# Reordering the first transfers of a macaron block over two DMA queues

**Profile.** How to read it: one execution, slowest core, us unless ns; L and a number is a source line. 1 busy time by engine, 2 the same in 40 slices (tenths; PEclk the granted TensorE clock), 3 DMA queues, 4 the chain that set the end, 5 groups by cost and what they waited for, 6 DMA issues and landing times.

```text
span 252.6 us, 4360 instructions
## 1 busy us (share of the span) xinstructions
PE 218.9 (87%) x1327; PEld 149.0 (59%) x1327; DVE 200.3 (79%) x567; ACT 124.5 (49%) x192; POOL 128.4 (51%) x145
## 2 busy tenths in 40 slices
PE   4959299999992689999999999999869899999940
PEld 1514199999991244334334345447535699999930
DVE  3958558999997685998999989997667479999840
ACT  2500144445340374999999989734400445454200
POOL 8372677345554001176998988204003777355460
PEclk9997779999998589999999999999967999999995
DMA  6799833201111500000000000001540333111110
GB/s 174 209 367 376 310 106 103 66 21 36 42 34 43 166 0 3 0 0 0 0 0 3 0 0 0 3 3 48 149 137 12 97 101 106 38 37 34 43 41 3
DMA packets 19350, 18.38 MB, mean 73 GB/s; under 512 B 2944, under 2 KB 16512, under 8 KB 19200
## 3 DMA queue, kind: packets, MB, share of 16 engines
q1 hardware_dynamic: 16768, 11.80, 15.0%
q0 software_dynamic: 2560, 6.30, 8.1%
HBM read 11.80 MB, written 6.29 MB: 72 GB/s over the span
## 4 chain that ended last, share of the span: by engine, by line
PE 67%; SPq 7%; DMA 7%; DVE 6%; issue 5%; POOL 2%; ACT 2%; POOLq 0%; DVEq 0%; ACTq 0%
PE p_a L868 9%; PE p_b L868 8%; PE p_y L877 7%; PE p_m L877 6%; PE p_y L985 6%; PE p_x L985 5%; PE p_b L924 5%; PE p_b L794 5%; DMA rows<-pairs,tok_i 3%; PE p_a L917 3%; SPq L362 3%; POOL out_x L446 2%; SPq L348 2%; PE p_c L937 2%; DMA pairs<-xr 2%
## 5 line engine op out<-in xcount | busy, mean ns | idle before, releaser
L614 ACT COPY w_now<-w_sb 128x644 f32 x46 | 33.4, 731 | 25.1 <-DVE rows L1241 12.6
L440 POOL DMA_INDIRECT rows<-pairs,tok_i x32 | 32.5, 1014 | 16.9 <-issue 9.1
L794 PE MATMUL p_b<-ones_b 128*128 128x512 bf16 x101 | 31.8, 482 | 10.4 <-DMA xr<-x_rows 6.6
L1232 DVE TENSOR_SCALAR hT<-p_a,w_now 128x128 f32<-128x128 f32 x96 | 27.0, 344 | 11.0 <-PE p_a L868 10.4
L794 PEld LDWEIGHTS p_b<-ones_b 128*128 128x128 bf16 x101 | 11.6, 120 | 26.5 <-issue 14.1
L868 PE MATMUL p_a<-imb,w_now 128*128 x192 | 26.9, 284 | 0.1
L877 PE MATMUL p_y<-w_sb,hT 128*128 x192 | 25.6, 277 | 0.9 <-DVE hT L1232 0.9
L1232 DVE TENSOR_SCALAR hT<-p_b,w_now 128x128 f32<-128x128 f32 x88 | 24.8, 344 | 1.2 <-PE p_b L868 0.6
L868 PEld LDWEIGHTS p_a<-imb,w_now 128*128 128x128 f32 x192 | 24.1, 197 | 1.0 <-issue 0.6
L446 POOL DMA_INDIRECT x_rows<-rows,tok_i x16 | 15.8, 984 | 17.5 <-DVE rows L1249 17.2
L868 PE MATMUL p_b<-imb,w_now 128*128 x176 | 24.2, 282 | 0.0
(11 more groups left out here) (250 smaller groups left out, 410.4 us busy)
## 6 DMA issues: line engine op xcount, KB each, us to landing
w_sb<-in_w SPq DMA_DIRECT2D x2, 2048.0 KB, 8.9
pairs<-xn SPq DMA_DIRECT2D x8, 256.0 KB, 4.0
pairs<-xr SPq DMA_DIRECT2D x8, 256.0 KB, 4.3
xr<-in_x SPq DMA_DIRECT2D x4, 256.0 KB, 3.5
xr<-x_rows SPq DMA_DIRECT2D x4, 256.0 KB, 3.7
cw_sb<-in_conv_w SPq DMA_DIRECT2D x1, 512.0 KB, 4.4
w_sb<-in_b SPq DMA_DIRECT2D x1, 512.0 KB, 9.1
rows<-pairs,tok_i POOLq DMA_INDIRECT x32, 2.8
```

Of the source, the lines that this page charges most:

```text
L440: g_.indirect_dma_start(out=rows[:, b, :, :].rearrange("p i d -> p (i d)"), out_offset=None, in_=pairs[:, :], in_offset=bass.IndirectOffse ...
L614: nc.scalar.copy(w1_now[:, i % 3, :], w1_sb[:, bass.ds(e, 1), :].rearrange("p a h -> p (a h)")).then_inc(w1_ready, 1)
L794: mm(p_b[:, :], ones_b[:, :], ones, start=True, stop=True)
L1232: last = ts(hT[:, i % 2, P * j:P * (j + 1)], p_h[i % 2][:, P * j:P * (j + 1)], w1_now[:, i % 3, HID + j:HID + j + 1], 0.0, ALU.add, ALU.max)
```

**Starting point.**

| | before |
|---|---|
| median of 3 runs | 252.94 us (252.74 to 254.66) |
| profiled execution, its own time / span | 254.35 us / 252.6 us |
| PE busy | 218.9 us (87%) |
| DVE busy | 200.3 us (79%) |
| ACT busy | 124.5 us (49%) |
| POOL busy | 128.4 us (51%) |
| q1, the hardware DMA queue | 16768 packets, 11.80 MB, 15.0% of 16 engines |
| mean granted clock of TensorE | 0.935 |

**Reference program.**

```python
x = x + 0.5 * ffn(layernorm(x))      # 8 experts of 512 hidden units, top 1 by the gate
x = x + attn(layernorm(x))           # projection, conv of 4 taps, phases, cumsum, heads
x = x + 0.5 * ffn(layernorm(x))

def ffn(x):
    top1 = argmax(x @ gate_w.T + gate_b)
    for e in range(8):
        y = relu(x @ w1[e].T + b1[e]) @ w2[e].T + b2[e]
        out = out + where(top1 == e, y, 0)

def attn(x):
    z = causal_conv4(x @ in_proj_w, conv_w) + conv_b
    x_val, gate, s = z[:, :128], silu(z[:, 128:256]), z[:, 256:]
    p = exp(clip(scale * s)) * time_weight
    num = cumsum(p * poly(x_val) * [cos, sin](x_val * theta)); den = cumsum(p)
    return (rms(num / den) * norm_scale @ [W_re, W_im]) * gate @ out_proj_w
```

**Change tried.** The loads of x are split over SyncE's queue (groups 0 and 2) and ScalarE's (groups 1 and 3). The small loads and b1 move to ScalarE's queue. On SyncE's queue follow the stores of x, half of w1, the stores of xn, the other half of w1, w2 and the b2 broadcast; the conv weights are loaded once the fourth gather has landed, and multiplied by VectorE after the first expert stage. The reloads are split over both queues like x. In the second stage, x of a group is stored ahead of its xn.

```diff
--- before.py
+++ after.py
@@ -214,6 +214,8 @@
         s_x = [sem(f"s_x{g}") for g in range(NG)]
         s_gate = sem("s_gate")
         s_small = sem("s_small")
+        s_cw = sem("s_cw")
+        s_b1 = sem("s_b1")
         s_w1 = sem("s_w1")
         s_w2 = sem("s_w2")
         s_b = sem("s_b")
@@ -302,7 +304,7 @@
         dve_step = sem("dve_step")
         pool_step = sem("pool_step")
         reduced = lambda c: (0, M, M + 2, 2 * M + 2, 3 * M + 2)[c + 1]
-        N_SMALL = 10 * 16
+        N_SMALL = 9 * 16
 
         def numbers(engine, table, i, top):
             _, values = nc.values_load_multi_w_load_instructions(
@@ -332,43 +334,43 @@
         def _(sp):
             x_v = x.rearrange("(n p) d -> p n d", p=P)
             x1_v = x1_rows.rearrange("(n p) d -> p n d", p=P)
-            for g in range(NG):
+            for g in (0, 2):
                 sp.dma_start(xr[:, GT * g:GT * (g + 1), :], x_v[:, GT * g:GT * (g + 1), :]).then_inc(s_x[g], 16)
             sp.wait_ge(ones_ready, 2)
             sp.dma_start(gw_sb[:, 0:E], gate_w).then_inc(s_gate, 16)
             sp.dma_start(gb_sb[:, :], gate_b.broadcast_to([P, E])).then_inc(s_gate, 16)
-            for dst, src in ((inw_sb[:, :], in_w),
-                             (cw_sb[:, :, :].rearrange("p a b -> p (a b)"), conv_w.broadcast_to([P, CK * 2 * D])),
-                             (cbv_sb[:, 0:1], conv_b[:, 0:D].rearrange("a p -> p a")),
-                             (cbv_sb[:, 1:2], conv_b[:, D:2 * D].rearrange("a p -> p a")),
-                             (th_sb[:, :], theta), (sp_sb[:, :], score_par),
-                             (dl_sb[:, :], deriv.broadcast_to([P, 3])),
-                             (ns_sb[:, :, :], norm_scale), (wri_sb[:, :, :, :], w_reim),
-                             (ow_sb[:, :], out_w)):
-                sp.dma_start(dst, src).then_inc(s_small, 16)
-            sp.dma_start(w1_sb[:, :, 0:HID], w1).then_inc(s_w1, 16)
-            sp.dma_start(b1_sb[:, :, :], b1).then_inc(s_b, 16)
+            def store_x(f, g):
+
+                t = slice(GT * g, GT * (g + 1))
+                if f == 0:
+                    sp.wait_ge(s_x[g], 16)
+                else:
+                    sp.wait_ge(x_ready, g + 1)
+                sp.dma_start(pairs_v[:, t, 1, :], xr[:, t, :]).then_inc(s_pairs, 16)
+
+            def store_xn(f, g):
+
+                t = slice(GT * g, GT * (g + 1))
+                xn_waits(sp, 2 * NG * f + g, GT - 1)
+                sp.dma_start(pairs_v[:, t, 0, :], xn[:, t, :]).then_inc(s_pairs, 16)
+
+            for g in range(NG):
+                store_x(0, g)
+            sp.dma_start(w1_sb[:, 0:E // 2, 0:HID], w1[:, 0:E // 2, :]).then_inc(s_w1, 16)
+            for g in range(NG):
+                store_xn(0, g)
+            sp.dma_start(w1_sb[:, E // 2:E, 0:HID], w1[:, E // 2:E, :]).then_inc(s_w1, 16)
+            sp.dma_start(w2_sb[:, :, :, :], w2).then_inc(s_w2, 16)
             sp.dma_start(w1_sb[:, :, HID + HC:WID], b2.rearrange("a (e d) -> a e d", e=E).broadcast_to([P, E, D])).then_inc(s_b, 16)
-
-            def store_pairs(f):
-                for g in range(NG):
-                    t = slice(GT * g, GT * (g + 1))
-                    if f == 0:
-                        sp.wait_ge(s_x[g], 16)
-                        xn_waits(sp, g, GT - 1)
-                    else:
-                        sp.wait_ge(x_ready, g + 1)
-                        xn_waits(sp, 2 * NG + g, GT - 1)
-                    sp.dma_start(pairs_v[:, t, 0, :], xn[:, t, :]).then_inc(s_pairs, 16)
-                    sp.dma_start(pairs_v[:, t, 1, :], xr[:, t, :]).then_inc(s_pairs, 16)
-
-            store_pairs(0)
-            sp.dma_start(w2_sb[:, :, :, :], w2).then_inc(s_w2, 16)
+            sp.wait_ge(s_rows[NG - 1], 16)
+            sp.dma_start(cw_sb[:, :, :].rearrange("p a b -> p (a b)"), conv_w.broadcast_to([P, CK * 2 * D])).then_inc(s_cw, 16)
             sp.wait_ge(s_scat, 16 * NT)
-            for g in range(NG):
+            for g in (0, 2):
                 t = slice(GT * g, GT * (g + 1))
                 sp.dma_start(xr[:, t, :], x1_v[:, t, :]).then_inc(s_x1[g], 16)
-            store_pairs(1)
+            for g in range(NG):
+                store_x(1, g)
+                store_xn(1, g)
 
         @block.gpsimd
         def _(pool):
@@ -503,7 +505,7 @@
                                      ALU.subtract, ALU.mult).then_inc(xnp_ready, 1)
 
             token_blocks(0)
-            pool.wait_ge(s_b, 32)
+            pool.wait_ge(s_b1, 16)
             g_.tensor_copy(w1_sb[:, :, HID:HID + HC], b1_sb[:, :, :]).then_inc(b1_ready, 1)
             passes(0)
             polynomial(0)
@@ -580,15 +582,31 @@
                 act.wait_ge(var_ready, f + 1)
                 nc.scalar.activation(ln[:, 6, :], ln[:, 7, :], ACT.Sqrt).then_inc(sd_ready, 1)
 
+            x1_v = x1_rows.rearrange("(n p) d -> p n d", p=P)
+
             def time_weights():
 
                 act.wait_ge(pre_dve, 1)
                 nc.scalar.activation(ln1[:, 1:2], ln1[:, 0:1], ACT.Exp, scale=-1.0).then_inc(pre_act, 1)
                 act.wait_ge(pre_dve, 2)
                 nc.scalar.activation(dl_sb[:, :], dl_sb[:, :], ACT.Exp).then_inc(pre_act, 1)
+                act.wait_ge(s_scat, 16 * NT)
+                for g in (1, 3):
+                    t = slice(GT * g, GT * (g + 1))
+                    act.dma_start(xr[:, t, :], x1_v[:, t, :]).then_inc(s_x1[g], 16)
                 act.wait_ge(pre_dve, 3)
                 nc.scalar.activation(tw[:, :], pos[:, :], ACT.Exp, scale=ln1[:, 0:1]).then_inc(pre_act, 1)
 
+            x_v = x.rearrange("(n p) d -> p n d", p=P)
+            for g in (1, 3):
+                act.dma_start(xr[:, GT * g:GT * (g + 1), :], x_v[:, GT * g:GT * (g + 1), :]).then_inc(s_x[g], 16)
+            for dst, src in ((th_sb[:, :], theta), (cbv_sb[:, 0:1], conv_b[:, 0:D].rearrange("a p -> p a")),
+                             (cbv_sb[:, 1:2], conv_b[:, D:2 * D].rearrange("a p -> p a")),
+                             (ns_sb[:, :, :], norm_scale), (wri_sb[:, :, :, :], w_reim),
+                             (sp_sb[:, :], score_par), (dl_sb[:, :], deriv.broadcast_to([P, 3])),
+                             (inw_sb[:, :], in_w), (ow_sb[:, :], out_w)):
+                act.dma_start(dst, src).then_inc(s_small, 16)
+            act.dma_start(b1_sb[:, :, :], b1).then_inc(s_b1, 16)
             act.wait_ge(ones_ready, 1)
             nc.scalar.activation(spare[:, 0:1], ones_b[:, 0:1], ACT.Sqrt)
             roots(0)
@@ -616,8 +634,8 @@
                 act.wait_ge(ids_ready, f + 1)
                 es = [e for i in range(0, NPASS, FEW) for e in numbers(mybir.EngineType.Activation, exp_i, i, E - 1)]
                 if f == 0:
-                    act.wait_ge(s_w1, 16)
-                    act.wait_ge(s_b, 32)
+                    act.wait_ge(s_w1, 32)
+                    act.wait_ge(s_b, 16)
                     act.wait_ge(b1_ready, 1)
                 act.wait_ge(tok_ready, f + 1)
                 for i in range(NPASS):
@@ -1249,7 +1267,7 @@
                     stt(x, p_ys[i % 2][:, 0:P], maskh[:, i:i + 1], x, ALU.mult, ALU.add).then_inc(yb_ready, 1)
 
                 if f == 0:
-                    dve.wait_ge(s_b, 32)
+                    dve.wait_ge(s_b, 16)
                 bs = [b for i in range(0, NPASS, FEW) for b in numbers(mybir.EngineType.DVE, blk_i, i, NT - 1)]
                 xs = [rows[:, bass.ds(b, 1), 1, :].rearrange("p a d -> p (a d)") for b in bs]
                 relu(0)
@@ -1301,10 +1319,15 @@
 
             def attention_weights():
 
-                tt(cw_sb[:, :, :], cw_sb[:, :, :], over(inw_sb[:, 0:2 * D], CK), ALU.mult).then_inc(wz_ready, 1)
                 dve.wait_ge(wri_ready, 1)
                 for i in range(2 * M):
                     tt(wbd_sb[:, i, :, :], over(wri_sb[:, i // M, i % M, :], K), each(head_mask[:, :], H), ALU.mult).then_inc(wbd_ready, 1)
+
+            def conv_weights():
+
+                dve.wait_ge(s_cw, 16)
+                dve.wait_ge(s_small, N_SMALL)
+                tt(cw_sb[:, :, :], cw_sb[:, :, :], over(inw_sb[:, 0:2 * D], CK), ALU.mult).then_inc(wz_ready, 1)
 
             def score_weights():
 
@@ -1443,6 +1466,7 @@
             time_axis()
             softplus()
             derivative_mix()
+            conv_weights()
             norm(1)
             to_free(NG + 2)
             to_free(NG + 3)
```

**After the run.** New time over old: 0.9891, so faster.

| | before | after |
|---|---|---|
| median of 20 runs | 254.94 us (252.74 to 258.04) | 251.82 us (250.40 to 253.94) |
| ratio, with its 95% interval | | 0.9891 [0.9869, 0.9912] |
| span of the profiled execution | 252.6 us | 249.3 us |
| DMA share of the first 10 us | 0.67 | 0.90 |
| q1, q10 (hardware DMA queues) | 11.80 MB, none | 10.50 MB, 1.31 MB |

The kernel is 1.1% faster by the ratio of its runs, and the interval of the ratio stays clear of 1. The three runs shown ahead of the prediction (252.94 us) were low ones; over 20 runs the kernel before takes 254.94 us.

The account below looks back on a forecast made before the run. The start of the first expert stage, where the gather waits for the last store of the row pairs, was taken to set the end. Sum: 4.2 - 1.0 = 3.2 us gained, giving 249.7 us, range 247.9 to 252.6.

Parts of the forecast that it names:

- The bound of 4.2 us: Start of first expert stage: at most 3.02 us sooner to the first expert matmul plus 1.21 us to the output matmul.
- Off for b2: First expert stage: about 1 us taken off, as b2 is last of the large transfers and each expert's weight copy waits.
- the forecast's slower case: b2 lands near 31 us, first square root is pushed back, first matmul a microsecond after 31.81: 254.0 us in all.
- The conv weights' multiply and the reload on two queues: At the reload: the multiply moves into the short wait, and two queues may give back its cost: zero.
- the idle third of the first 10 us: Kernel start: DMA engines busy for only 0.67 of it; using the rest pulls transfers forward by at most 3.3 us.

**Why the prediction was nearly right.**

The forecast was 249.7 us from 252.94, which is 3.2 us or 1.3% less; measured were 3.1 us between the medians and 1.1% by the ratio, 0.9891 [0.9869, 0.9912], at a level 2 us higher for both kernels. The mechanism was right: the start of the first expert stage set the gain. That the sum came out so closely was luck, because its terms missed in opposite ways: it took 4.2 us at the start of the stage, 1.0 off for b2 and nothing behind, and the trace shows 3.9, nothing and 0.5 us.

**The main cause.** The first expert stage needs the stored row pairs and the expert weights, and all of these are sent by one queue. Before the change SyncE issued ten other loads ahead of them (nine of 0.5 to 144 KB and the conv weights), one every 0.47 us, until 8.63 us, and the DMA engines were busy for only 0.67 of the first 10 us; after it they were busy for 0.90, and the last large transfer landed at 26.8 instead of 30.5 us. So the first gather starts 1.56 us sooner (24.52 instead of 26.08), and its rows reach TensorE after 3.14 instead of 4.81 us, another 1.67 us. From there to the first expert matmul it is 0.54 us longer (1.46 against 0.92, as TensorE first turns the second tile, whose rows come then), and from there to the first output matmul 1.21 us shorter: 3.90 us in all.

With the transfers split over both queues and the conv weights put off, but the large transfers in their old order, the kernel took 0.9926 [0.9889, 0.9963] of the time before, and the first output matmul started 3.4 us earlier, of the 3.9 us of the whole change. With the new order alone on SyncE's queue it was slower, 1.0115 [1.0038, 1.0192], as b2 landed only at 32.4 us. With all of the change but the stores of xn behind the weights, the ratio was 0.9987 [0.9952, 1.0022]: the last pair landed at 26.16, and the gather waited for it until 27.12. So it is mainly the split, and not the strict order, that made the gain: 0.74% of the 1.09%, and 3.4 of 3.9 us in the trace. What counts within the split is not shown. With only the nine small loads and b1 moved to ScalarE's queue the first output matmul came 2.4 us earlier in the trace, but the ratio was 0.9969 [0.9922, 1.0015]; with only the conv weights put off it was 1.0017 [0.9973, 1.0061].

The Trainium skill, "DMA: Bandwidth & Descriptors", section "Issuing engines are not separate DMA queues", says that issuing from several engines only saves the sequencer's time, "which is usually small relative to the DMA itself". The saving is seen in these traces: with the split and the old order w1 was issued at 2.84 us instead of 8.68. For one of the loads ahead of it the second half holds as well, 0.43 us of issue against 2.8 to 4.4 us until it landed; but ten in a row took 4.7 us, which is not small beside the 8.8 us of the 2 MB of w1 behind them.

**The bound of 4.2 us.** The forecast took the second expert stage as the picture of an undisturbed start: 3.02 us up to the first expert matmul and 1.21 us from there to the first output matmul. Measured: 31.81 - 29.12 = 2.69 and 1.21 us, together 3.90. The first part is short by 0.15 us, by which the token order came later, and by 0.18 us in which the stage took 5.68 instead of 5.50 us. The matmuls ran at the granted clock of 1.00 and took 1.15 instead of 2.07 us. With 14 more useless matmuls in the kernel before they did so too, but the gather's rows came 1.3 us later and the time stayed (1.0003 [0.9955, 1.0051]), so how much of the measured time is the clock's is argued from the trace, not shown by a run.

**Off for b2, which is issued last and which the copies of weights wait for: forecast 1 us, measured about none.** This is the step that failed; the 1 us was worked out from no row. b2 landed at 26.8 us, and ScalarE, which reads its pass tables into registers until 27.1 us, made its first copy at 27.35, 0.17 us later than before, about as late as the token order was. The first expert matmul waited for something else: TensorE turns the second tile ahead of it, at 28.92, 2.86 us after that tile's gather was issued (2.87 in the second expert stage). The bracket of that row names ScalarE's copy, which ended at the same time, but in the program the turning waits for the rows alone. The mechanism is real all the same: with the new order alone, all other loads still ahead on SyncE's queue, b2 landed at 32.4 us, the copy started at 32.53 and the first expert matmul 1.75 us later than before, as the forecast's slower case had it (b2 near 31 us, the matmul a microsecond later).

**The conv weights' multiply and the reload on two queues: forecast zero, measured 0.25 us lost.** From the issue of the reload to its first statistics it took 3.29 us on two queues against 2.89 on one; counted from the issue, VectorE was done with all statistics 0.30 us sooner all the same. But 20 useless matmuls start when the first group has landed, and TensorE turns nothing before they are through. Timeline of the kernel before and, below it, of the kernel after:

```profile
...
81.59 2.01 SPq L370 DMA_DIRECT2D xr<-x_rows  x4
...
91.47 0.60 PE L804 MATMUL p_t<-ident,xn 128*128 128x128 f32 x4
...
```

```profile
...
77.94 0.92 SPq L370 DMA_DIRECT2D xr<-x_rows  x2
77.95 1.03 ACTq L596 DMA_DIRECT2D xr<-x_rows  x2
...
81.23 3.19 DVE L1151 BATCH_NORM_STATS2 st<-xr 128x6 f32<-128x128 f32 x16
81.25 6.98 PE L812 MATMUL p_b<-ones_b 128*128 128x512 bf16 x20 [7.07 <-DMA xr<-x_rows]
...
88.07 0.60 PE L822 MATMUL p_t<-ident,xn 128*128 128x128 f32 x4
...
```

TensorE turns the first rows at 88.07, 10.13 us after the issue, against 91.47 - 81.59 = 9.88 us before. The multiply itself held next to nothing back: it ended at 81.23, as the first group landed (TensorE, which waited for that group alone, started at 81.25). Another 0.28 us went in the expert stage: between the first output matmul (3.90 us sooner) and the last (73.03 against 76.65, 3.62 us sooner); what took it is not shown. So 3.9 - 0.28 - 0.25 leaves about 3.4 us; the two spans differ by 3.3.

**What pulls the transfers forward.** The forecast named the idle third of the first 10 us, at most 3.3 us of transfer time, and said that bytes do not shrink; the share rose to 0.90, and the end of the large transfers moved by 3.7 us. Ahead of the expert stage bytes do shrink: the 0.52 MB of conv weights go later. Estimated from the rows, the higher share is worth 2.3 us and these bytes 1.4 us, at the 358 GB/s that the engines moved from 10 to 20 us. The forecast named the early stores of x, the halved w1, the small loads and the place of w2 and b2 in one breath and did not say which of them counts. The runs put the split ahead of the order, and leave open which of its parts counts most.

**What to carry to other kernels.**

Where a kernel's start waits for transfers, read when each is issued and how busy the DMA engines are until then. A share well under 1, as 0.67 here, is a sign that the issuing may set the pace, and not the bytes: taking the conv weights alone away left the engines idle for longer (ratio 1.0017), while moving small loads and half of x to another engine's queue, with the conv weights put off as well, gave 0.9926. Putting what is needed first ahead in the queue pays only when what is put last still arrives in time; compute its landing as well. A fixed number of useless matmuls behind a load makes that load's first landing, not its last, the one that counts.

**What the runs showed of the hardware.**

Issuing can take as long as the transfers ahead. In the changed kernel with the stores of xn put behind w1, w2 and b2 (4.5 MB, issued from 6.78 to 9.59 us), the four of them took SyncE from 9.95 to 22.35 us to issue, up to 6.81 us for one. The view of that store's line in that kernel gives min, median and max in ns:

```profile
...
L355 SPq DMA_DIRECT2D pairs<-xn x8: 359/626/6810, 10.0 to 182.0; - x8
...
```

On SyncE that holds back only what stands behind it in the queue; ScalarE has computations behind its issues. There the 12 issues of the change took until 7.23 us and moved its first table load from 0.80 to 7.26 us; it was through with it and the operation behind it at 8.75 us, and the variances for its first square root were ready at 8.81, so nothing was lost, by 0.06 us. With the same issues and w1 and b2 ahead of the pairs, the issuing took until 7.86 us, the square root started at 9.29 with the variances ready at 8.59, and the token order came 0.6 us later than before.
